# Normalising x on ScalarE instead of VectorE in an attention and expert-layer kernel

## The diff under test

The product `(x - mean) * rstd` on VectorE becomes `Identity(rstd * x + bias)` on ScalarE, with `bias = -mean * rstd` made by two more ScalarE activations on one column. It stands at the end of ScalarE's turn where it stood at the end of VectorE's; the semaphore `s_ln` now counts four steps per tile.

```diff
-        rstd = sb(pa, "rstd", [128, 2], F32)
+        rstd = sb(pa, "rstd", [128, 4], F32)
...
             def ln_first(t):
                 s.wait_ge(s_stat, 3 * t + 3)
                 s.activation(rstd[:, 0:1], mv[:, 1:2], AF.Ln, bias=cst[:, 0:1]).then_inc(s_ln, 1)
+                s.activation(rstd[:, 2:3], mv[:, 0:1], AF.Identity, scale=-1.0).then_inc(s_ln, 1)
 
             def ln_second(t):
-                s.wait_ge(s_ln, 2 * t + 1)
+                s.wait_ge(s_ln, 4 * t + 2)
                 s.activation(rstd[:, 1:2], rstd[:, 0:1], AF.Exp, scale=-0.5).then_inc(s_ln, 1)
+                s.wait_ge(s_ln, 4 * t + 3)
+                s.activation(rstd[:, 3:4], rstd[:, 2:3], AF.Identity, scale=rstd[:, 1:2]).then_inc(s_ln, 1)
+
+            def normal(t):
+                s.wait_ge(s_ln, 4 * t + 4)
+                if t > 0:
+                    s.wait_ge(s_tx, t)
+                s.activation(xn_tm[:], xbuf(t)[:], AF.Identity, bias=rstd[:, 3:4], scale=rstd[:, 1:2]).then_inc(s_xn, 1)
...
                 if solve:
                     power_a(u, 4, psY)
                     power_b(u, 4)
+                if i + 2 < NT:
+                    normal(i + 2)
...
-            def normal(t):
-                v.wait_ge(s_ln, 2 * t + 2)
-                if t > 0:
-                    v.wait_ge(s_tx, t)
-                v.tensor_scalar(xn_tm[:], xbuf(t)[:], mv[:, 0:1], rstd[:, 1:2],
-                                ALU.subtract, ALU.mult).then_inc(s_xn, 1)
...
                 if ends:
                     x1_half(e, 1)
-                if i + 2 < NT:
-                    normal(i + 2)
```

More of the change, by code:

```diff
@@ L437, in act @@
             ln_second(0)
+            normal(0)
             for i in range(-1, NT + 3):
@@ L858, in stats @@
                 if t > 0:
-                    v.wait_ge(s_ln, 2 * t)
+                    v.wait_ge(s_ln, 4 * t)
                 v.bn_stats(bst[:, 0:6], xt[:, 0:512]).then_inc(s_stat, 1)
@@ L890, in dve @@
             gather_stats(0)
-            normal(0)
             prep.on(v.memset(onesblk[:], 0.0))
```

## The computation

```python
def _layernorm(x, axis=-1, eps=1e-5):
    m = jnp.mean(x, axis=axis, keepdims=True)
    v = jnp.var(x, axis=axis, keepdims=True)
    return (x - m) / jnp.sqrt(v + eps)
...
    x = x + _L0_attn_ref(_layernorm(x, axis=-1), Wq, Wk, Wv, Wo, alpha_raw, beta_raw)
    x = x + _L0_ffn_ref(_layernorm(x, axis=-1), controller, f1, f2, bias)
```

## The kernel as it stood

| | |
|---|---|
| time, median of 3 runs | 1416.42 us (1412.2 to 1436.03) |
| the profiled execution: its time | 1419.78 us |
| its span on the slowest core (8 cores: 1404.1 to 1418.2) | 1418.2 us |
| busy in the span: TensorE, VectorE, ScalarE, GpSimd | 83%, 65%, 56%, 48% |
| busy from 100 to 900 us (attention): TensorE, VectorE, ScalarE, GpSimd | 698.2, 535.3, 438.4, 538.2 us |

### One profiled run, no edit

One profiled execution on the slowest core, in us unless ns is written; L12 is line 12 of the kernel. 1 busy time (PEld: TensorE's weight loads), 2 busy tenths in 40 slices (PEclk: granted clock), 3 DMA queues, 4 the chain that ended last, 5 costly groups with the idle time before them and its releaser, 6 DMA issues. The chain is left out here.

```text
span 1418.2 us, 67499 instructions; the slowest of 8 cores (1404.1 to 1418.2 us)
## 1 busy us (share of the span) xinstructions
PE 1170.5 (83%) x28876; PEld 703.6 (50%) x28876; DVE 920.3 (65%) x1218; ACT 801.0 (56%) x1178; POOL 677.9 (48%) x564
## 2 busy tenths in 40 slices
PE   1678888888889888899888888887767779887898
PEld 0245545555445554455554554554444466543665
DVE  3256666657666676666675765655568487794776
ACT  0155555545556555556555555545348776488775
POOL 3276756766667775667676666776301000011000
PEclk9799999999999999999999999998658799987999
DMA  9822222222222222222222222213224484751947
GB/s 161 146 44 43 48 46 47 51 44 45 44 51 46 52 48 40 42 52 47 51 49 40 54 46 40 37 34 76 39 85 147 135 255 137 236 168 57 299 125 235
DMA packets 75154, 122.05 MB, mean 86 GB/s; under 512 B 13408, under 2 KB 38000, under 8 KB 74864
## 3 DMA queue, kind: packets, MB, share of 16 engines
q1 hardware_dynamic: 48128, 92.30, 21.3%
q0 software_dynamic: 26736, 25.44, 14.0%
HBM read 117.93 MB, written 41.94 MB: 113 GB/s over the span
## 5 line engine op out<-in xcount | busy, mean ns | idle before, releaser
L876 DVE CAST W<-psW 128x1024 bf16<-128x1024 f32 x155 | 189.0, 1220 | 66.8 <-PE psW L674 66.6
L410 ACT CAST A<-psXY 128x1024 bf16<-128x1024 f32 x124 | 125.6, 1013 | 137.6 <-PE psXY L609 137.6
L414 ACT CAST B<-psXY 128x1024 bf16<-128x1024 f32 x124 | 125.9, 1016 | 75.4 <-PE psXY L609 75.1
L514 PE MATMUL psD<-wk_sb,xnf 128*128 128x512 bf16 x512 | 136.2, 402 | 26.5 <-DMA wk_sb<-wkT 12.3
L1152 POOL TENSOR_TENSOR psel<-permT_sb,gmask_sb 128x256 bf16<-128x256 bf16 x32 | 20.1, 629 | 258.3 <-DVE permT_sb L1384 229.0
L582 PE MATMUL psD<-wo_sb,o_fm 128*128 128x512 bf16 x512 | 134.2, 410 | 6.9 <-issue 3.6
L549 PE MATMUL psD<-wq_sb,xnf 128*128 128x512 bf16 x512 | 129.1, 386 | 9.2 <-DMA wq_sb<-wqT 6.2
L369 POOL TENSOR_TENSOR sq_sb<-kraw 128x1024 f32<-128x1024 f32 x32 | 60.6, 1892 | 153.3 <-ACT kraw L418 153.3
L524 PE MATMUL psD<-wv_sb,xnf 128*128 128x512 bf16 x512 | 129.1, 386 | 1.6 <-issue 1.5
L1165 ACT CAST R<-P 128x1024 bf16<-128x1024 f32 (+1 forms) x128 | 110.4, 906 | 13.7 <-PE P L1244 11.9
L381 POOL TENSOR_TENSOR kt<-kraw,rk 128x1024 bf16<-128x1024 f32 x32 | 60.9, 1902 | 106.1 <-ACT rk L466 106.1
(11 more groups left out here) (147 smaller groups left out, 2702.6 us busy)
## 6 DMA issues: line engine op xcount, KB each, us to landing
out<-ring SPq DMA_DIRECT2D x64, 256.0 KB, 3.4
ring<-f1d SPq DMA_DIRECT2D x56, 256.0 KB, 4.2
ring<-f2d SPq DMA_DIRECT2D x56, 256.0 KB, 5.1
xy<-x SPq DMA_DIRECT2D x68, 128.0 KB, 2.4
f1d<-f1w POOLq DMA_DIRECT2D x128, 64.0 KB, 2.5
f2d<-f2w POOLq DMA_DIRECT2D x128, 64.0 KB, 2.6
x1d<-x1b SPq DMA_DIRECT2D x64, 128.0 KB, 2.3
xy<-x1d SPq DMA_DIRECT2D x32, 256.0 KB, 3.5
```

The costliest lines, as they stand in the source:

```text
L410: s.copy(A[k][:], src).then_inc(s_a, 1)
L414: s.copy(B[k][:], psX).then_inc(s_b, 1)
L514: ins = t.matmul((psD0, psD1)[hf][:, :], xn_fm[i % 2][:, kc * 128:(kc + 1) * 128], wk_sb[:, kc * 1024 + hf * 512:kc * 1024 + hf * 512 + 51 ...
L876: v.tensor_copy((Wf if k == 5 else W[k % 2])[:], psW[:, 0:1024]).then_inc(s_w, 1)
```

## On the chip

Run time went down by 1.7%.

The kernel after takes 1390.99 us (median of 4 runs, 1389.63 to 1392.3) against 1415.77 us before in the same comparison; the ratio is 0.9833, with a 95% interval from 0.9811 to 0.9856. That is a gain of 1.4 to 1.9%, or about 24 us. One run of the kernel before (1436.03 us) and one of the third experiment (1413.75 us, with a granted clock of 0.90 to 0.92 on the cores of one die and 0.94 on the others) were slow, and the ratios leave them out, as does the time given for that experiment. Quotients of the medians differ from the ratios by about 0.1%. The profiled execution took 1390.4 us, and its span on the slowest core was 1388.8 us (cores 1372.8 to 1388.8; before 1404.1 to 1418.2).

The account below looks back on a forecast made before the run. It took TensorE, busy 698 of 800 us in the attention part, and its waits as the bound. Removing 29 to 41 us of waits, less a quarter to a third, left about 28 us: 1388 us, between 1366 and 1410 us.

Parts of the forecast that it names:

- The wait falls away: TensorE's wait before the product of W and AI vanishes, VectorE being freed of 3.9 us per turn: 29 to 41 us.
- A quarter to a third of the gain is lost, as idle time put down to issue: TensorE's other idle stretches may grow when it reaches them earlier; a quarter to a third off, leaving about 28 us.
- ScalarE's part costs nothing: The 1024-wide activation, about 1.0 us, fits where ScalarE idles 3.35 us; two one-column activations cost about 0.2 us each.
- the rival: ScalarE's 1.4 us per turn falls wholly on the path, 45 us, giving 1461 us; slower by over 2% had chance 0.06.
- The second activation: One-column ScalarE activation ahead of the Exp for the softmax's reciprocals; may delay that Exp by 0.2 to 0.5 us.
- faster by over 2%: Outcome case for the whole kernel's time: a gain of more than 2%, given chance 0.50.
- within 2%: Outcome case for the whole kernel's time: a change of no more than 2% either way, given chance 0.44.

Follow-up runs that it names:

- the third experiment: Kernel before, normalisation at its old place on VectorE but writing xn_tm as 128-column runs with gaps of 8, in two instructions: 1396.91 us, ratio 0.9868.

## Afterwards

### Why the prediction was right

**The main cause.** On VectorE the normalisation stood ahead of two operations that TensorE waits for, the addition that makes AI and the copy of W, and it took 3.9 us in most turns. TensorE lost 24.4 us between 100 and 900 us waiting for that copy. With the normalisation on ScalarE this wait is gone in the trace (VectorE is idle ahead of AI in all 28 turns), and the kernel went from 1415.77 to 1390.99 us. With the same operation put back on VectorE at its old place, writing a tile that nothing reads while ScalarE went on making the real one, the kernel took 1420.64 us, and TensorE waited 22.8 us for the copy again. So it is VectorE's time at that place that counts, and not where xn_tm is made.

**"The wait falls away": right.** The prediction read it from one turn, where TensorE stood idle for 1.90 us behind the copy of W, and from the sum of such waits, 24.4 us on the matmul side over 26 turns; scaled to 31 turns that was 29 us, and up to 41 us by the weight loads. After the change VectorE is idle for 1.10 us before AI in the turn that was looked at, and W is ready 1.09 us before it is needed. The smaller of the two sums was the one to go by: of the 34.6 us on the side of the weight loads 16.4 us are still there after the change.

**"A quarter to a third of the gain is lost, as idle time put down to issue": right in kind, and a little less.** At the very product that had waited, TensorE's idle time without a named cause rose from 0.5 to 5.7 us, which is 5.2 of 24.4 us or 21%. With VectorE held up again it was 0.2 us, and in the two kernels that kept the normalisation on VectorE but freed the path (moved, or written in another form) 6.8 and 7.0 us. The 5.7 us are seven stops inside the product. They fall in turns in which the kernel before waited 1.51 to 1.90 us for W, so a wait that had been hidden behind the one for W comes to light. What that wait is stays open: the profile names no releaser. The net at this product, 25.0 us before less 5.7 us after for 27 products, is 22 us for 31, and the kernel gained about 24 us.

**"ScalarE's part costs nothing": right.** The product took 1.25 us, not the 1.0 us that was read off a copy of the same size, and the second one-column activation 0.30 us, not 0.2. But ScalarE still stands idle for 2.21 us behind it. With the product cut to 128 columns, 0.75 us shorter, the kernel took 1397.2 us, no less than with all 1024. The 0.50 us that were left of it and the two one-column activations were not priced by themselves; the two kernels that freed the path without any of this on ScalarE were no faster, at 1401.09 and 1396.91 us. So the rival, by which ScalarE's added time falls wholly on the path and the kernel takes 1461 us, is out. The second activation put off the start of the Exp for the softmax's reciprocals from 0.20 to 0.49 us behind the start of the Exp for rstd, within the 0.2 to 0.5 us forecast. GpSimd's wait for those reciprocals grew from 56.7 us in 26 turns to 66.9 us in 27, 0.3 us per turn, and the turn still became 0.85 us shorter.

**The time: 1388 us forecast, 1390.99 us measured.** The forecast gain of 28 us lies just above the measured 20 to 27 us (the interval of the ratio times 1415.77 us). It comes out of the larger sum alone: 41 us less a quarter to a third is 27 to 31 us, 29 us less as much is 19 to 22 us. The measured gain lies between the two, so that 1388 us came as close as 3 us is in part luck. The chance was a little too high on "faster by over 2%" (0.50): the gain is 1.4 to 1.9%, inside "within 2%" (0.44).

**What the prediction did not explain.** It took the 3.9 us as given, though its own row showed a shortest of 1.06 us. The operation itself is short: moved to a place on VectorE where GpSimd stands idle, it took 0.80 us in every turn. About 3 us of the 3.9 were a wait for GpSimd's instructions. So an engine with room was not needed: with the operation kept on VectorE and only moved, the kernel took 1401.09 us (ratio to before 0.9884, 0.9848 to 0.9919); with it at its old place but writing its result as runs of 128 columns with gaps, in two instructions, 1396.91 us (0.9868, 0.983 to 0.9905). Both intervals overlap that of the change (0.9811 to 0.9856), so whether ScalarE brings a few microseconds more than these stays open.

### What to carry to other kernels

When one instruction's shortest and usual durations differ several times over, look at what the other engines do at its end: an end that keeps step with another engine's instructions is a wait, and a later place or another form of the instruction may cure it as well as another engine. An engine that is idle for a third of the time can still set the pace, if a long operation stands in its list just ahead of a short one that the bottleneck needs. Of a named wait on the bottleneck expect the matmul side's sum, less what then shows up as another wait at the same place (21% in this one case).

### What the runs showed of the hardware

A tensor_scalar from float32 to bf16 in SBUF, 128x1024, takes 0.80 us on VectorE beside an idle GpSimd and up to 5.45 us beside a busy one; it ended 0.55 to 0.57 or 1.11 to 1.14 us after a GpSimd instruction on tensors in all 27 cases. The Trainium skill, page SBUF — State Buffer, section Who interferes with whom, says that VectorE and GpSimd share a pair of ports, that VectorE's two-port modes (which tensor_scalar can enter) take it as an exclusive lock for a whole instruction, and that the other engine blocks fully. By that rule the traces agree: the operation waits and then runs, and the GpSimd instruction that meets it is stretched from 1.91 to 2.39 us.

The same arithmetic written as five and three runs of 128 columns, at the old place, took 0.93 and 0.66 us in every turn and kept GpSimd's instruction at 1.91 us. The Trainium skill, page VectorE: DVE Perf Modes, section What auto-detection actually checks, makes the two-port mode of a one-source operation depend on outermost sizes of source and destination that are both even or equal. The run agrees with that too, if the source's runs, which lie without gaps, count as one: 640 against 5 and 384 against 3 are neither. The times fit as well. From 384 to 640 columns the new form takes 0.27 us more, 1.05 ns a column; at that pace 1024 columns would take 1.33 us (an estimate from these two times), where the old form takes 0.80 us beside an idle GpSimd. So the new form is the slower one, and wins because it doesn't wait.

Not expected: the operation that started at 406.61 us, while one GpSimd instruction was ending, was passed by the next one, which began only at 407.44 us and ran its usual 2.13 us. The same page on SBUF has the engine that issues first win; this row differs, and who is let in first stays open. Also open are TensorE's stops within the product of W and AI, with nothing that the profile shows to wait for. In the kernel after and in the two that kept the work on VectorE they fall in the same turns and after the same matmuls (15, 22, 28, 1, 7, 14 and 20 of 32; the latter two have one more, after 9); the one after 28 lasted 0.17, 0.45 and 0.72 us. VectorE and ScalarE do different things in the three, so the stops seem to go with a place in TensorE's own list of instructions; that is argued and not tested.
